# The GCN layer's PReLU as two centred products on turned rows, and the channel norm of the edge slots on turned rows

## The edit

In GcnRows the slope is written as a*z + (1 - a)*relu(z) with z = xW + b, and both terms are centred by their weights. TensorE makes z turned (`hidden`, one product of 512 columns for a step), ScalarE writes relu(z + b) into `hidden_rows`, and eight products for a step add x times the centred a*W and relu(z) times (1 - a)(I - 1/96) into `product`. VectorE then adds x alone. Its two operations for the slope, the row total and the centring are gone, the turned rows have three buffers, and in the stage "own" ScalarE scales the rows by the inverse deviation. The slots' channel norm uses ChannelNormRows in place of NormRows, with the scaling left on VectorE.

```diff
@@ -1101,6 +1101,7 @@
 
 
     signals = ("summed", "turned", "copied", "product", "taken")
+    held = 2
 
     def __init__(self, nc, k, tag, dense, batches, x, out, sums=None, skip=None, scatter=None, banks=2, turned_by_act=False):
         self.sums, self.skip, self.banks, self.turned_by_act = sums, skip, banks, turned_by_act
@@ -1111,7 +1112,7 @@
         self.row_buffers(ph)
         self.x_rows = self.tiles["x"][:, :, :, 0:C]
         self.given = self.x_rows if self.sums is None else self.tiles["sums"]
-        self.turned_rows = self.sb(ph, "turned_rows", [C + 1, 2, 4, P])
+        self.turned_rows = self.sb(ph, "turned_rows", [C + 1, self.held, 4, P])
         self.turned = [ph.psum(f"{self.tag}_turned{n}", [C, 4, P]) for n in range(self.banks)]
         self.product = [ph.psum(f"{self.tag}_product{n}", [P, 512])[:, 0:4 * C].rearrange("p (n c) -> p n c", c=C)
                         for n in range(self.banks)]
@@ -1127,9 +1128,9 @@
         if not 0 <= q < 2 * self.count:
             return
         eng.wait_ge(self.sem(ph, "turned"), q + 1)
-        if q >= 2:
-            eng.wait_ge(self.sem(ph, self.after_turn), q - 1)
-        into, what = self.turned_rows[0:C, q % 2, :, :], self.turned[q % self.banks][:, :, :]
+        if q >= self.held:
+            eng.wait_ge(self.sem(ph, self.after_turn), q - self.held + 1)
+        into, what = self.turned_rows[0:C, q % self.held, :, :], self.turned[q % self.banks][:, :, :]
         if act:
             self.nc.scalar.activation(into, what, ACT.Copy).then_inc(self.sem(ph, "copied"), 1)
         else:
@@ -1261,16 +1262,20 @@
 
 
 
-    normed, width, after_turn = True, WIDE, "product"
-
-    def __init__(self, nc, k, tag, dense, batches, x, W, b, slope, out, sums=None, scatter=None, turned_by_act=False):
-        self.W, self.b, self.slope = W, b, slope
-        super().__init__(nc, k, tag, dense, batches, x, out, sums, None, scatter, 2, turned_by_act)
+    signals = Linear.signals + ("hidden", "activated")
+    normed, width, after_turn, held = True, WIDE, "product", 3
+
+    def __init__(self, nc, k, tag, dense, batches, x, W, b, slope, out, sums=None, scatter=None, scaled_by_act=False):
+        self.W, self.b, self.slope, self.scaled_by_act = W, b, slope, scaled_by_act
+        super().__init__(nc, k, tag, dense, batches, x, out, sums, None, scatter, 2, True)
 
     def buffers(self, ph):
         self.linear_buffers(ph)
-        self.w, self.a = self.sb(ph, "w", [C + 1, C]), self.sb(ph, "a", [P, 1])
-        self.low = self.sb(ph, "low", [P, 2, 4, C])
+        self.w, self.a, self.c0 = self.sb(ph, "w", [C + 1, C]), self.sb(ph, "a", [P, 1]), self.sb(ph, "c0", [C, 1])
+        self.straight, self.bent = self.sb(ph, "straight", [C + 1, C]), self.sb(ph, "bent", [C, C])
+        self.mean, self.rest = self.sb(ph, "mean", [C + 1, 1]), self.sb(ph, "rest", [C, 1])
+        self.hidden_rows = self.sb(ph, "hidden_rows", [C, 2, 4, P])
+        self.hidden = [ph.psum(f"{self.tag}_hidden{n}", [C, 4, P]) for n in range(self.banks)]
         if self.sums is not None:
             self.scaled = self.sb(ph, "scaled", [P, self.GROUP, C])
             self.factor = self.sb(ph, "factor", [P, self.GROUP])
@@ -1280,10 +1285,12 @@
         sp.dma_start(self.w[0:C, :], self.W).then_inc(setup, 16)
         sp.dma_start(self.w[C:C + 1, :], self.b.rearrange("(o c) -> o c", o=1)).then_inc(setup, 16)
         sp.dma_start(self.a[:, :], row_of(self.slope)).then_inc(setup, 16)
+        with self.nc.allow_non_contiguous_dma(reason="one column of 96"):
+            sp.dma_start(self.c0[:, :], self.b.rearrange("(c o) -> c o", o=1)).then_inc(setup, 16)
 
     def freed(self, ph, sp, i):
         super().freed(ph, sp, i)
-        sp.wait_ge(self.sem(ph, "filled"), i + 1)
+        sp.wait_ge(self.sem(ph, "centred"), i + 1)
 
     def add(self, ph, dve, i):
         if self.sums is not None and 0 <= i < self.count:
@@ -1300,57 +1307,87 @@
             nc.vector.tensor_tensor(self.given[:, m, :, :], self.given[:, m, :, :], self.scaled[:, :, :], ALU.add)\
               .then_inc(self.sem(ph, "summed"), 1)
 
+    def centre(self, ph, dve, i): pass
+
     def vector_setup(self, ph, dve):
+        nc, own = self.nc, None
         self.norm_setup(ph, dve)
-        self.nc.vector.memset(self.turned_rows[C:C + 1, :, :, :], 1.0).then_inc(self.sem(ph, "spare"), 1)
-        dve.wait_ge(self.sem(ph, "setup"), 48)
+        own = self.own
+        nc.vector.memset(self.turned_rows[C:C + 1, :, :, :], 1.0).then_inc(self.sem(ph, "spare"), 1)
+        dve.wait_ge(self.sem(ph, "setup"), 64)
+        own.step(nc.vector.tensor_reduce(self.mean[:, :], self.w[:, :], AX_X, ALU.add))
+        own.step(nc.vector.tensor_scalar(self.rest[:, :], self.a[0:C, :], -1.0, 1.0, ALU.mult, ALU.add))
+        own.step(nc.vector.tensor_scalar(self.bent[:, :], self.k.ident[0:C, 0:C], -1.0 / C, None, ALU.add))
+        own.wait()
+        own.step(nc.vector.tensor_scalar(self.mean[:, :], self.mean[:, :], -1.0 / C, None, ALU.mult))
+        own.step(nc.vector.tensor_scalar(self.bent[:, :], self.bent[:, :], self.rest[:, 0:1], None, ALU.mult))
+        own.wait()
+        own.step(nc.vector.tensor_scalar(self.straight[:, :], self.w[:, :], self.mean[:, 0:1], None, ALU.add))
+        own.wait()
+        own.step(nc.vector.tensor_scalar(self.straight[:, :], self.straight[:, :], self.a[0:C + 1, 0:1], None, ALU.mult))
+        own.wait()
+        dve.sem_inc(self.sem(ph, "spare"), 1)
         self.add(ph, dve, 0)
 
     def vector(self, ph, dve, q):
         nc, i, m = self.nc, q // 2, q // 2 % self.DEPTH
         if q % 2:
             self.add(ph, dve, (q + 3) // 2)
-        if not self.turned_by_act:
-            self.copy(ph, dve, q + 2, False)
         if 0 <= q < 2 * self.count:
             if q % 2 == 0 and i >= self.DEPTH:
                 self.left(ph, dve, i - self.DEPTH)
             g0 = q % 2 * 4
-            low, what = self.low[:, q % 2, :, :], self.product[q % self.banks][:, :, :]
+            self.landed(ph, dve, i)
             dve.wait_ge(self.sem(ph, "product"), q + 1)
-            if q >= 2:
-                dve.wait_ge(self.sem(ph, "taken"), q - 1)
-            self.own.step(nc.vector.tensor_scalar(low, what, 0.0, self.a[:, 0:1], ALU.min, ALU.mult))
-            self.own.wait()
-            nc.vector.scalar_tensor_tensor(self.rows[:, m, g0:g0 + 4, :], what, 0.0, low, ALU.max, ALU.add)\
-              .then_inc(self.sem(ph, "taken"), 1)
+            nc.vector.tensor_tensor(self.rows[:, m, g0:g0 + 4, :], self.product[q % self.banks][:, :, :],
+                                    self.x_rows[:, m, g0:g0 + 4, :], ALU.add).then_inc(self.sem(ph, "taken"), 1)
             if q % 2:
+                self.own.step(nc.vector.tensor_copy(self.wide_rows[:, m, :, C:WIDE], self.tiles["x"][:, m, :, C:WIDE]))
                 dve.wait_ge(self.sem(ph, "taken"), q + 1)
-                self.landed(ph, dve, i)
-                self.own.step(nc.vector.tensor_copy(self.wide_rows[:, m, :, C:WIDE], self.tiles["x"][:, m, :, C:WIDE]))
-                self.own.step(nc.vector.tensor_tensor(self.rows[:, m, :, :], self.rows[:, m, :, :], self.x_rows[:, m, :, :],
-                                                      ALU.add))
                 self.own.wait()
-                dve.sem_inc(self.sem(ph, "filled"), 1)
+                dve.sem_inc(self.sem(ph, "centred"), 1)
         self.vector_norm(ph, dve, q)
 
     def scalar_setup(self, ph, act):
-        act.wait_ge(self.sem(ph, "spare"), 2)
+        act.wait_ge(self.sem(ph, "setup"), 64)
+        act.wait_ge(self.sem(ph, "spare"), 3)
 
     def scalar(self, ph, act, q):
-        if self.turned_by_act:
-            self.copy(ph, act, q + 2, True)
+        s = q + 1
+        self.copy(ph, act, q + 2, True)
+        if 0 <= s < 2 * self.count:
+            act.wait_ge(self.sem(ph, "hidden"), s + 1)
+            if s >= 2:
+                act.wait_ge(self.sem(ph, "product"), s - 1)
+            self.nc.scalar.activation(self.hidden_rows[:, s % 2, :, :], self.hidden[s % self.banks][:, :, :], ACT.Relu,
+                                      bias=self.c0[:, 0:1]).then_inc(self.sem(ph, "activated"), 1)
         self.scalar_norm(ph, act, q)
 
     def tensor_setup(self, ph, pe):
-        pe.wait_ge(self.sem(ph, "setup"), 48)
-        pe.wait_ge(self.sem(ph, "spare"), 2)
+        pe.wait_ge(self.sem(ph, "setup"), 64)
+        pe.wait_ge(self.sem(ph, "spare"), 3)
 
     def tensor(self, ph, pe, q):
+        n, h = 2 * self.count, q + 1
         self.turn(ph, pe, q + 2)
-        if 0 <= q < 2 * self.count:
-            pe.wait_ge(self.sem(ph, "copied"), q + 1)
-            self.multiply(ph, pe, q, self.turned_rows, self.w[:, :])
+        if 0 <= h < n:
+            pe.wait_ge(self.sem(ph, "copied"), h + 1)
+            if h >= self.banks:
+                pe.wait_ge(self.sem(ph, "activated"), h - self.banks + 1)
```

(55 more changed lines are left out.)

## The computation

```python
def _L1_gnn_ref(x, W, b, prelu_a, edge_index):
    ...
    norm = dinv[row] * dinv[col]
    h = x @ W
    msg = h[row] * norm[:, None]
    out = jax.ops.segment_sum(msg, col, num_segments=n) + b
    return jnp.where(out >= 0, out, prelu_a * out)

def _L2_gnn_ref(...):
    ...                      # h: Chebyshev sums, mixed by a softmax
    mean = jnp.mean(h, axis=0)
    var = jnp.mean((h - mean) ** 2, axis=0)
    h = (h - mean) * jax.lax.rsqrt(var + BN_EPS) * bn_gamma + bn_beta
    return jax.nn.relu(h)

x = _layernorm(x + _L0_gnn_ref(x, edge_index), axis=-1)
x = _layernorm(x + _L1_gnn_ref(x, L1_gnn_W, L1_gnn_b, L1_gnn_prelu_a, edge_index), axis=-1)
x = _layernorm(x + _L2_gnn_ref(x, edge_index, ...), axis=-1)
x = _layernorm(x + _L3_gnn_ref(x, edge_index, edge_weight1, ...), axis=-1)
```

## The kernel as it stood

| what | us |
|---|---|
| median of three executions (lowest, highest) | 14526.22 (14521.36, 14529.68) |
| the profiled execution, and its span | 14521.27, span 14519.6 |
| busy over the span: DVE, POOL, PE, ACT | 8613.3, 8127.0, 5141.8, 3939.6 |
| gcn_slots, DVE: `low` (L1323) and `rows` (L1325) | 59.7 and 54.6 (98 each; means 609 and 557 ns) |
| gcn_slots, DVE: add of x (L1331), row total (L1040), centring (L1042) | 46.6, 46.1, 46.9 (49 each) |
| cheb_norm, DVE: sum of product and skip (L1735) | 107.3 (196; mean 547 ns) |
| cheb_norm slots, DVE: L1682, L1684, L1688, L1040, L1042 | 45.5, 46.9, 47.0, 46.3, 46.9 (49 each) |
| cheb_norm, ACT: turned copy with relu (L1718) | 150.0 (196; mean 765 ns) |
| gine stages, ACT: relu of `hidden` (L1237) | mean 685 ns |
| four transposes of one step at clock 0.50 (gcn_slots, L1156) | 1.06 |
| POOL: gathers of own (L1803) | 388.2 busy, 118.9 idle by issue, 392 of them |
| gcn_slots, idle of DVE before L1323, for PE | 3.5 |
| own, cheb_norm: idle of PE or DVE for the other (L1164 for L1325; L1735 for L1164) | 44.1; 83.5 |

### One profiled run, no edit

How to read it: one execution, slowest core, us unless ns; L and a number is a source line. 1 busy time by engine, 2 the same in 40 slices (tenths; PEclk the granted TensorE clock), 3 DMA queues, 4 the chain that set the end, 5 groups by cost and what they waited for, 6 DMA issues and landing times. The chain is left out here.

```text
span 14519.6 us, 105608 instructions
## 1 busy us (share of the span) xinstructions
PE 5141.8 (35%) x25061; PEld 4156.3 (29%) x25061; DVE 8613.3 (59%) x14550; ACT 3939.6 (27%) x10228; POOL 8127.0 (56%) x8280
## 2 busy tenths in 40 slices
PE   0000002000000001200005444576767977888876
PEld 0000002000000001100005334455546976666554
DVE  8870345444444445522477678776755778568865
ACT  0000011000000001100262342266644257654431
POOL 0557777777777777777407750177763000640767
PEclk9955555555555555555555555587878965899555
DMA  6200234433433444411375433344466667777753
GB/s 218 112 5 1 52 90 138 118 114 113 118 114 113 118 114 122 129 54 54 125 239 161 129 118 108 108 140 131 137 208 225 229 239 272 244 252 242 224 168 110
DMA packets 955385, 2071.04 MB, mean 143 GB/s; under 512 B 318121, under 2 KB 323519, under 8 KB 938640
## 3 DMA queue, kind: packets, MB, share of 16 engines
q1 hardware_dynamic: 689040, 1702.87, 34.3%
q0 software_dynamic: 265728, 361.43, 11.1%
HBM read 1251.36 MB, written 822.13 MB: 143 GB/s over the span
## 5 line engine op out<-in xcount | busy, mean ns | idle before, releaser
L731 POOL DMA_INDIRECT hop_raw<-hop_table,i_hop x2352 | 2219.5, 944 | 734.3 <-issue 686.3
L527 POOL DMA_INDIRECT gine_raw<-x,i_near x392 | 376.2, 960 | 1433.4 <-POOLq L89 1314.2
L755 DVE TENSOR_TENSOR hop_rows<-hop_raw,hop_factors 128x672 f32<-128x672 f32 x336 | 289.8, 863 | 1494.4 <-DMA hop_raw<-hop_table,i_hop 1494.4
L825 PE MATMUL hop_rows<-hop_chain,src_carries 128*128 128x96 f32 x12 | 4.3, 450 | 3023.6 <-DVE hop_chain L801 3023.6
L833 ACT ACTIVATE hop_keeps<-src_inner 128x672 f32<-128x672 f32 x336 | 255.4, 762 | 2664.9 <-DVE hop_chain L801 2613.0
L527 POOL DMA_INDIRECT cheb_raw<-cheb_table,i_cheb x784 | 817.0, 1042 | 245.1 <-issue 236.5
L825 PEld LDWEIGHTS hop_rows<-hop_chain,src_carries 128*128 128x128 f32 x12 | 3.0, 311 | 3024.9 <-issue 3024.9
L527 POOL DMA_INDIRECT cheb_raw<-x,i_near x392 | 447.0, 1140 | 647.8 <-POOLq L89 528.6
L527 POOL DMA_INDIRECT gine_raw<-conv,i_near x392 | 395.7, 1009 | 603.4 <-POOLq L89 484.2
L1803 POOL DMA_INDIRECT own_raw<-x,i_dst x392 | 388.2, 990 | 594.7 <-POOLq L89 475.6
L1594 PE MATMUL cheb_base_product<-folded,cheb_base_turned_rows 97*128 97x292 f32 x1568 | 561.8, 514 | 180.0 <-ACT cheb_base_mixed L1553 180.0
(11 more groups left out here) (538 smaller groups left out, 21337.1 us busy)
## 6 DMA issues: line engine op xcount, KB each, us to landing
hop_res<-hop_table SPq DMA_DIRECT2D x336, 336.0 KB
hop_table<-hop_sums SPq DMA_DIRECT2D x336, 336.0 KB
part<-cheb_put_mixed SPq DMA_DIRECT2D x49, 1168.0 KB
cheb_slots_ends_part<-part SPq DMA_DIRECT2D x49, 1168.0 KB
start_x_x<-x_and_map SPq DMA_DIRECT2D x98, 400.0 KB, 3.7
x<-start_x_rows SPq DMA_DIRECT2D x98, 400.0 KB
cheb_base_term<-x SPq DMA_DIRECT2D x98, 400.0 KB
mid<-cheb_base_rows SPq DMA_DIRECT2D x98, 400.0 KB, 4.5
```

Source lines behind the costliest of these rows:

```text
L527: pool.indirect_dma_start(out=raw_rows[:, b % RAW, g, :], out_offset=None, in_=table, in_offset=bass.IndirectOffsetOnAxis(ap=index[:, t:t ...
L731: pool.indirect_dma_start(out=raw_rows[:, b % RAW, g, :], out_offset=None, in_=table, in_offset=bass.IndirectOffsetOnAxis(ap=index[:, t:t ...
L755: nc.vector.tensor_tensor(by_channel(b).rearrange("p c t -> p t c"), raw[:, b % RAW, :, :], spread(weights[:, at], C), ALU.mult).then_inc( ...
L825: nc.tensor.matmul(carried, side.carries[:, :], chain[:, (batches - 1) % LINES, :, EDGE - 1], start=True, stop=True).then_inc(s["carried"], 1)
```

## Forecast, written ahead of the run

VectorE was taken to bound gcn_slots, with TensorE taking over and its clock deciding. Terms of -105 (gcn_slots), +15 (own), -65 (gcn) and -10 (cheb_norm) gave -165 us: 14361 us, 8 times in 10 between 14240 and 14470.

## Timing with the edit

The kernel now needs 2.2% less time.

The kernel after took 14199.62 us (median of 4 executions, 14198.33 to 14210.64) against 14525.52 us for the kernel before: a ratio of 0.9776, 95% interval 0.9761 to 0.9792, or 326 us less.

The account below looks back on a forecast made before the run.

Parts of the forecast that it names:

- forecast -105 us: gcn_slots: VectorE falls to 267 us, TensorE takes over with a rising clock, about 360 us after a slow start.
- the bad case: gcn_slots: the clock stays at 0.50 and the stage takes 655 us, +165.
- the prediction's sum: GCN stages, TensorE: transposes 1.06, a 512-column product 1.91, twice 1.86; 6.7 us a step at clock 0.50, 328 us at full clock.
- The prediction's 655 us of TensorE work at half clock: GCN stages: TensorE's new work for 49 batches at clock 0.50, against 328 us at full clock.
- a mean clock near 0.6: gcn: VectorE loses 200 us, ScalarE gains 67, TensorE's 655 at half clock leave little room; -65 us.
- forecast +15: own: VectorE's saving brings nothing, 655 us of TensorE work would not fit at 0.50, the clock rises in part.
- the bound: own: the stage ends with its gathers, 388 us busy and 119 of issue, 507 of 515 us.
- 200 us less of VectorE work: own: VectorE's 200 us less brings nothing, because the gathers end the stage.
- TensorE's 860 us at half clock: cheb_norm: TensorE's demand grows by half to some 860 us in a stage of 680; term -10 us.
- The price of the VectorE work: cheb_norm: VectorE loses about 130 us, while ScalarE gains 75 on 483.
- The case against: Clock 0.50 in all four stages: own +140, gcn_slots +165, cheb_norm +180, gcn unchanged; near 15010 us; slower by over 0.2%: 0.09.
- Its two signs: Against it, gine1's 0.94 with TensorE nearly full; for it, cheb_norm's 0.59 with TensorE busy 70%.

## Looking back

### Why the forecast had the right direction and half of the size

The main cause of the measured gain: VectorE lost 171 to 235 us of work in each of four stages. In a GCN batch the two operations for the slope, the add, the row total and the centring went, 5.2 us, for two sums of 0.55 us each. With that work put back as operations on scratch tiles and all else left as after the change, the kernel took 14649.1 us, 449 us more than the 14199.6 after the change and 124 more than before. The loss lay in the same four stages: gcn_slots 254.5 us, gcn 131.5, cheb_norm 37.1 and own 23.7.

What TensorE took over is not free: its new work added to the kernel before, with VectorE's left in place, gave 14667.4 us against 14525. And it paid in own and gcn because the clock rose: with two buffers of turned rows instead of three it stayed at 0.50 there, and the kernel took 14413.2 us. No run took VectorE's work off alone.

By the times of the four stages the forecast was 163 us short. gcn makes 78 of it, cheb_norm 56 and own 33, while gcn_slots was 4 us the other way.

**gcn_slots (forecast -105 us, measured -101): the reasoning held in the main.** VectorE was near full before, busy 456 us of 500; its work fell to 267 us and a batch from 9.2 to 7.2 us. TensorE became the busiest engine, 318.6 us of 399, and was granted 0.93. It was nearer to the bad case than the prediction allowed: with VectorE's work back the stage took 653 us at 0.57, and with only TensorE's work added to the kernel before 644 at 0.59. A batch took 12.3 us then, more than VectorE's 9.4 us of work (462 us over 49 batches) and more than TensorE's at full clock (6.7 us by the prediction's sum). TensorE was busy 543 us of 652 and waited 100 us for VectorE's sums; VectorE waited 153 us for products. So neither engine's work hid behind the other's. The prediction's 655 us of TensorE work at half clock is near the 653 by chance: 61 us of the stage lie ahead of its first store, and TensorE was not busy throughout. Whether the low clock or the waits came first is not shown.

**gcn (forecast -65, measured -143): the step that failed was the size of this term, set by a mean clock near 0.6 that would leave TensorE little room.** The clock was 0.69, and the third buffer of turned rows had been given no weight. With two buffers instead of three the stage kept 0.50 and took 657 us. TensorE was busy 602 of them, a step at 6.1 us; the prediction had 6.7 us a step and 655 us, which is near the stage's time by chance. So 56 us of the gain are there at half clock, and the other 87 come with the third buffer, mostly through the clock: with two buffers and one more product in each step, more work than before, the clock was 0.72 and the stage 583 us. Both parts need the work off VectorE. With it back, three buffers and the new TensorE work, the stage took 701.7 us at 0.57, and GpSimd, which gathers the edge rows, waited 106.6 us for ScalarE to scale them (`gcn_rows`); it waited 126.5 us before the change and 3.0 after. ScalarE held the gathers because it waited for VectorE's results, and the amount of VectorE's work counts for more than the wait for the centring: that wait, put back on top, cost 34 us more.

**own (forecast +15, measured -17.5): the bound was right, two terms were wrong.** The stage ends with its 392 gathers, so VectorE's work is off that chain. The clock was again taken too low: it was 0.74, and only at 0.50, with two buffers, TensorE took the stage to 621 us. And the floor itself moved, since gathers got shorter: 388 us busy before, 370 after, and 393 with VectorE's work back, where the stage took 521 us (see the last section). So the step that 200 us less of VectorE work would bring nothing here was wrong: it shortened the gathers.

**cheb_norm (forecast -10, measured -66): the step that failed set TensorE's 860 us at half clock against the gain.** The clock rose to 0.80, and it did not set the time: with VectorE's work back and ScalarE's square again waiting for it, the stage took 662.4 us at 0.75, as it did before at 0.59. The price of the VectorE work was also low: 130 us, where 171 were measured and the durations of the five operations before, less two sums, give 179. The wait of ScalarE for the slots' centring had no term at all, though the waits of the kernel before show it:

```profile
ACT cheb_norm_ends_square L1081 <- DVE cheb_norm_ends_rows L1042: 166.5, 49, 3.6
PE cheb_norm_x_turned L1156 <- ACT cheb_norm_x_turned_rows L1718: 163.3, 66, 5.3
```

ScalarE was busy 483 of 671 us and waited 166 of the rest here; TensorE's idle time stood behind ScalarE. Putting back the work alone cost 37 us, the wait 29 more. The busiest now are ScalarE, 548 of 605 us, and the transfers, whose DMA share is 0.84; which of them ends the stage is not shown. TensorE's weight loads wait 104 us there for `cheb_norm_x_skip`.

**The case against** was a clock held at 0.50 in all four stages. It did not come, but it was real for two: with two buffers of turned rows own and gcn sat at 0.50, and the third buffer kept them from it. The forecast had no step for that, so that the clock rose there as it did is luck. Its two signs were no measure of this: the 0.94 of another stage showed that the clock can rise and not that it would here, and a partly busy TensorE was lifted after all, in own to 0.74 with 408 us busy of 493.

What stays open is why gcn_slots with two buffers kept 0.95 while own and gcn, with the same program for TensorE, kept 0.50, and why gcn moves between 0.62 and 0.80 from one 100 us to the next after the change. Whether the level a stage gets depends on what ran before it is not tested; own with two buffers had 0.64 in its first 24 us and then fell to 0.50.

### What to carry to other kernels

When work moves to TensorE, price it at both clocks and compare each with the slowest other engine. Where that engine lies between the two prices, the stage can run slower than either engine at its best: here 12.3 us a batch for VectorE's 9.4 and TensorE's 6.7 at full clock. Look at the granted clock as well as the busy share, which was 499 of 500 us in the slow case. Where the clock is low and the engine has a small wait in each step, a buffer more or work in the gap is worth a try: either brought 120 us in own. And where an in-order engine serves two jobs, follow its waits: ScalarE held by one job's VectorE chain held the other job's gathers.

### What the runs showed of the hardware that was not expected

**A stage with more TensorE work ran faster.** With two buffers of turned rows, one more product of 128 columns in each step took own from 620.8 to 498.1 us and gcn from 657.2 to 582.8, as the granted clock went from 0.50 to 0.82 and from 0.50 to 0.72. By the Trainium skill ("TensorE: Matmul & The Clock Gate", Part 1) the clock follows how busy TensorE has been of late. The trace agrees in direction; but the busy time of the profile does not tell it, since 499.26 us busy in 500 went with 0.50.

**Gathers get longer beside VectorE operations with two SBUF inputs.** On the timeline of own in the kernel before, the gather that begins during the centring (L1042) takes 1.49 us, its neighbours 0.94:

```profile
7806.82 0.94 DVE L1040 TENSOR_REDUCE own_base_total<-own_base_rows 128x8 f32<-128x768 f32 x1
7806.84 0.94 POOL L1803 DMA_INDIRECT own_raw<-x,i_dst  x1 [0.30 <-issue]
7807.80 0.96 DVE L1042 SCALAR_TENSOR_TENSOR own_base_rows<-own_base_total,own_base_rows 128x768 f32<-128x768 f32 x1
7808.08 1.49 POOL L1803 DMA_INDIRECT own_raw<-x,i_dst  x1 [0.30 <-issue]
...
7808.90 0.96 DVE L1061 TENSOR_TENSOR own_base_rows<-own_base_rows,own_base_inverse 128x768 f32<-128x768 f32 x1
...
7809.88 0.94 POOL L1803 DMA_INDIRECT own_raw<-x,i_dst  x1 [0.30 <-issue]
```

All gathers of own, first before and then after the change, where L1042's work is gone and ScalarE does L1061's (minimum, median and maximum in ns, then first and last start):

```profile
L1803 POOL DMA_INDIRECT own_raw<-x,i_dst x392: 940/944/1633, 7597.5 to 8103.9; - x196
...
L1794 POOL DMA_INDIRECT own_raw<-x,i_dst x392: 940/944/991, 7596.8 to 8084.9; - x196
```

The longest was 1633 ns before and is 991 now, and the gathers' busy time fell from 388.19 to 369.73 us, 18.5 us where the stage lost 17.5. With VectorE's work put back on scratch tiles it was 393.12 and the longest 1708. Before the change all 48 gathers that began 0.14 to 0.75 us into an L1042 were longer, and each ended 1.76 to 1.78 us after it had begun, so about 0.81 after its end. Of the 22 that began during an L1331, another operation with two SBUF inputs, 21 began within 0.03 us of its start and took 0.94; the one that began 0.16 us into it took 1.61. A gather that was under way when L1042 began kept its 0.94. Row totals and operations that read PSUM, such as L1323, left the gathers at 0.94. The Trainium skill ("GPSIMD Engine Reference", Specifications) has GpSimd's SBUF interfaces shared with VectorE and in contention with operations of two SBUF inputs, and the trace agrees for the gathers that begin during one.
